# Causal attention and the ranked adapter in one stage, with the score blocks of two heads packed in PSUM banks

## Chip, cores and metric

The kernel runs on one core of a Trainium2 chip. The metric is the device time of one execution in microseconds (us). A core has TensorE for matrix products, VectorE, ScalarE and GpSimd for element work, and SyncE, which issues the transfers here; in rows of the profile they are PE, DVE, ACT, POOL and SP (SPq is SyncE's queue). Products land in eight PSUM banks of 128 partitions by 512 floats.

## What is computed

The program is two layers on x of 2 batches by 512 tokens by 512 features. The first (a Mamba2 mixer gated by a mixture of experts) is not touched. The second is, on a layernormed x:

```python
def _L1_attn_ref(x, wq, wk, wv, wo):            # 32 heads of 16, rotary q and k, causal
    scores = jnp.einsum('bnth,bnsh->bnts', q, k) * (1.0 / math.sqrt(h))
    scores = jnp.where(causal, scores, -jnp.inf)
    attn = jax.nn.softmax(scores, axis=-1)
    out = jnp.einsum('bnts,bnsh->bnth', attn, v)
    return jnp.einsum('btc,dc->btd', out, wo)
def _L1_ffn_ref(x, A, B, Wr):                   # the adapter: 64 experts of rank 16
    G = ...                                     # 64 gates a token, 16 of them not zero
    h = jnp.einsum('nd,krd->nkr', xf, A)
    out = jnp.einsum('nkr,kdr->nd', h * G[:, :, None], B) * SCALING
x = x + _L1_attn_ref(xn, ...) * _silu(_L1_ffn_ref(xn, ...))
```

The 64 x 16 rank rows of the adapter make 1024 columns, so its "down" product is 1024 x 512 by 512 x 1024 tokens and its "up" product the way back.

## The kernel before

The program is a row of stages, each a block of its own with its own SBUF and PSUM tensors and a barrier at its end: layernorm, a small projection, the mixer, the experts, layernorm again (`layernorm_phase`, "n1"), `qkv_phase`, `attention_phase`, `adapter_phase`. Within a stage each engine has one instruction list written out in the order of the Python loops, and semaphores between them; nothing is scheduled by a planner.

**Precision.** A float32 operand is split into a high and a low part of a type that TensorE takes fast, so a product of two is three matmuls (`matmul3`, lines 73 to 75). Queries and keys are split into three bf16 parts each, stacked in 96 rows (`KB`), and three more rows (to `KR` = 99) of the query stack `QS` take the negated row maxima in three bf16 parts against rows of the key stack `KS` that hold ones. So the product of the 99 rows is the score less its row's maximum, and the exponential can follow it directly.

**Attention** (`attention_phase`) goes in `NU` = 16 units of `HU` = 4 heads, eight units for each batch. A head's 512 queries by 512 keys are four blocks of 128 rows, of which the causal half is made: 128, 256, 384 and 512 columns. For each unit w:
- `maxima`: TensorE makes queries by keys (line 2028) into `p1` (three banks, one block each), VectorE adds a causal mask and takes each row's maximum in one operation (line 2247, each followed by a read of its accumulator).
- `turn_maxima`: four transposes (line 2035) put the maxima in rows; ScalarE negates and copies them twice (2117, 2118), GpSimd and ScalarE make the second and third part (2211, 2122, 2213), and `maxima_rows` on SyncE copies three rows into `QS` (1981).
- `scores`: TensorE makes keys by queries (2046) and adds the mask by a product of it with the identity (2047) into `p2` (three banks); ScalarE's `weigh` takes the exponential (2136) into `PT`.
- `values`: one unit later TensorE multiplies `PT` with the values, four heads at once in four column groups (2055), which also gives the denominators (a column of ones); ScalarE copies the result to `oT` (2142).
- `pack`: SyncE sends `oT` to memory and back (1989, 1993) so that two units fill 128 partitions; VectorE's `invert` takes reciprocals of the denominators (2257, four pieces a pair of units), GpSimd divides (2188), ScalarE and GpSimd split into `ons` (2149, 2193).
- `output`: `ons` by `wo` (lines 73 to 75), for the first batch within unit 11 (`OUT0`), for the second at the end.

TensorE's order is written by hand: in unit v each step makes a maxima block of unit v + 2, then a score block of unit v, and in the second head's steps the values of unit v - 1. The loads of a unit's stacks (`load`, line 1968) are issued three units ahead, when the scores of the unit that held the buffer are made. GpSimd's memset (line 2217) puts the ones into `KS`.

**The adapter** (`adapter_phase`) then makes 16 `down` tiles of four steps, weighed by the gates on VectorE, split on ScalarE and GpSimd, and 8 `up` tiles of eight steps of three matmuls, each followed by ScalarE's gate (line 2410), a product and a sum on VectorE (2464, 2468) and a store.

Of the kernel before, what the change touches and what calls it, by code (L numbers as in the profile page):

```python
# [15 lines left out]
P = 128  # L16
# [25 lines left out]
PTW = sum(L - P * j for j in range(TH))  # L42
# [41 lines left out]
def layernorm_phase(nc, x_dram, xT, ident, x_res, tag, s_acc=None, ahead=None, ident_dram=None, xn_dram=None):  # L84
# [3 lines left out]
    with ExitStack() as ctx:  # L88
# [21 lines left out]
        xn_kept = sem("xn_kept")  # L110
# [10 lines left out]
        def _(sp):  # L121
# [1758 lines left out]
def attention_phase(nc, q_stack, k_stack, V1, w_o, mask_dram, maskT_dram, ident, s_acc, g_dram, g_ranks, rows_dram):  # L1880
# [5 lines left out]
    with ExitStack() as ctx:  # L1886
        sb = lambda n, s, d=F32: ctx.enter_context(nc.sbuf_tensor(f"at_{n}", s, d))
        sem = phase_semaphores(nc, ctx, "at")
# [3 lines left out]
        SB, PR = 4, 6  # L1892
        QS = [sb(f"QS{i}", [KR, HU, L], BF16) for i in range(SB)]
        KS = [sb(f"KS{i}", [KR, HU, L], BF16) for i in range(SB)]
        wo_in = sb("wo_in", [P, 2, DM])
        wo = [sb(f"wo{i}", [P, KD, DM], F32R) for i in range(2)]
        mask = sb("mask", [P, L])
        maskf = sb("maskf", [P, P])
        maskT = sb("maskT", [P, P], BF16)
        identb = sb("identb", [P, P], BF16)  # L1900
        junk = sb("junk", [P, 2, L], BF16)
        mx = sb("mx", [P, 2, TH, HU])
        nm = sb("nm", [HU, L])
        nr = sb("nr", [HU, L])
        nparts = sb("nparts", [HU, 3, L], BF16)
        PT = sb("PT", [P, PR, PTW])
# [3 lines left out]
        rden = sb("rden", [P, L])  # L1910
        on = sb("on", [P, L])
# [3 lines left out]
        po = ctx.enter_context(nc.psum_tensor("at_po", [P, 512], F32))  # L1915
        px = ctx.enter_context(nc.psum_tensor("at_px", [P, 512], F32))
        ldc, ld_wo, const_d, wh_d, wl_d = sem("ldc"), [sem("ld_wo0"), sem("ld_wo1")], sem("const_d"), sem("wh_d"), sem("wl_d")
        ldq = [sem(f"ldq{i}") for i in range(SB)]
        ldm = [sem(f"ldm{i}") for i in range(SB)]
        s1, mx_d, mt, nm_d, nr_d, np1_d, np2_d, np3_d, s2, ex_d, pv, oT_d, on_d, oh_d, ol_d, fo, f_d = (sem(n) for n in (  # L1920
            "s1", "mx_d", "mt", "nm_d", "nr_d", "np1_d", "np2_d", "np3_d", "s2", "ex_d", "pv", "oT_d", "on_d", "oh_d",
            "ol_d", "fo", "f_d"))
        spread = sem("spread")
        bounced = [sem("bounced0"), sem("bounced1")]
        GP = NU
        ont_d, oht_d, olt_d = sem("ont_d"), sem("oht_d"), sem("olt_d")
        tile = lambda t: slice(t * P, (t + 1) * P)
        rden_d, rows_d = sem("rden_d"), sem("rows_d")
        packed = [sem("packed0"), sem("packed1")]
        block = ctx.enter_context(nc.Block())  # L1930
        UT = HU * TH
        off = [sum(L - P * i for i in range(j)) for j in range(TH)]


# [3 lines left out]
        px_order = [("m", 0)]  # L1938
        for v in range(NU):
            if v + 1 < NU:  # L1940
                px_order.append(("m", v + 1))
            if v == OUT0:
                px_order += [("o", i) for i in range(TH)]
        px_order.append(("o", TT - 1))
        last_bank = [p1[:, i, :] for i in range(3)] + [px[:]]
        out_bank = lambda i: px[:] if i < TH else last_bank[i - TH]

        def px_free(eng, use):

# [658 lines left out]
```

## Time and profile before

| | |
|---|---|
| time, median of 3 runs | 1582.66 us (1582.29 to 1584.23) |
| time of the profiled execution | 1581.51 us |
| its span from the first to the last instruction | 1579.7 us |
| mean granted TensorE clock | 0.957 |
| busy: TensorE, VectorE | 1434.6 us (91%), 1148.4 us (73%) |
| busy: GpSimd, ScalarE | 778.6 us (49%), 655.3 us (41%) |
| attention stage | about 1244 to 1480 us |
| adapter stage | about 1480 to 1579.7 us |

The page's busy shares are means over stages with different limits. TensorE's busy time counts pipelined products that overlap, so an order of time with the starts of its instructions says more than its share. The granted clock is given as a share of full speed: 1.00 is 2.4 GHz and 0.50 is 1.2 GHz.

### The profile page before, as it was taken

Reading aid. Unit: us, or ns where it says so; the run is one execution under the profiler, and the core shown is the slowest. Engines: PE = TensorE matmul, PEld = TensorE weight load, DVE = VectorE, ACT = ScalarE, POOL = GpSimd, SP = SyncE. Lnnn points to the kernel's source line nnn. Section 1 sums busy time; section 2 is a strip of 40 time slices with the busy share of each in tenths; the row PEclk is TensorE's granted clock in tenths of the full one; section 3 lists DMA queues with packets and bytes.
Section 4 is the critical chain, followed back from the end, with each engine's and each line's share of the span. In section 5 each row is a group of like instructions: output and inputs, shape, how many; then the busy total and the mean of one; then the engine's idle time right before and its main releaser. Section 6 shows DMA issues by size and latency. Waiting matters only on the chain. (4 is left out here: it accounts for less than half of the span.)

```text
span 1579.7 us, 25937 instructions
## 1 busy us (share of the span) xinstructions
PE 1434.6 (91%) x8280; PEld 1071.3 (68%) x8280; DVE 1148.4 (73%) x1885; ACT 655.3 (41%) x1230; POOL 778.6 (49%) x641
## 2 busy tenths in 40 slices
PE   4799999999999999999999989998389779899698
PEld 3578877788788777877887767776256433344487
DVE  5797898988978988889889763554688667754132
ACT  4344334433444334334443223552434167757321
POOL 3167567666666676666665623224463223323412
PEclk8899999999999999999999999999599789999799
DMA  5242333324333333233322154994345334431431
GB/s 182 81 134 94 94 108 121 100 74 118 119 101 95 106 111 99 88 113 105 114 93 81 41 195 136 388 357 147 137 137 198 89 102 144 147 115 72 136 108 47
DMA packets 90099, 198.54 MB, mean 126 GB/s; under 512 B 13281, under 2 KB 27425, under 8 KB 89633
## 3 DMA queue, kind: packets, MB, share of 16 engines
q1 hardware_dynamic: 86256, 185.20, 35.9%
q0 software_dynamic: 3760, 12.32, 2.5%
q8 instruction: 41, 0.67, 0.2%
q14 instruction: 42, 0.34, 0.1%
HBM read 167.39 MB, written 34.10 MB: 128 GB/s over the span
## 5 line engine op out<-in xcount | busy, mean ns | idle before, releaser
L925 DVE SCALAR_TENSOR_TENSOR ss_cv<-ss_pp,ss_cpar,ss_cv 128x511 f32<-128x511 f32 (+2 forms) x288 | 214.3, 746 | 26.6 <-ACT ss_cv L775 19.3
L945 DVE TENSOR_TENSOR_SCAN ss_Lm<-ss_daz,ss_id 128x1024 f32<-128x1024 f32 x64 | 198.7, 3104 | 0.4
L73 PE MATMUL ss_pp<-xT,wx 128*128 128x512 f32 x384 | 159.1, 414 | 13.7 <-PEq L62 8.9
L2247 DVE CUSTOM_DVE_ANT_0 at_junk<-at_p,at_mask 128x128 bf16<-128x128 f32 (+3 forms) x256 | 113.5, 483 | 65.7 <-PE at_p L2028 53.4
L74 PE MATMUL ss_pp<-xT,wx 128*128 128x512 f32 x384 | 150.8, 393 | 0.0
L75 PE MATMUL ss_pp<-xT,wx 128*128 128x512 f32 x384 | 150.5, 392 | 0.0
L1093 POOL TENSOR_TENSOR ss_CD<-ss_din,ss_Cc 128x1024 f32<-128x1024 f32 x48 | 120.0, 2500 | 20.3 <-ACT ss_Cc L795 20.3
L1120 POOL TENSOR_TENSOR ss_rstd<-ss_var,ss_half 128x1 f32<-128x1 f32 x64 | 67.5, 1055 | 115.1 <-DVE ss_var L1004 114.6
L2136 ACT ACTIVATE at_PT<-at_p 128x512 f32<-128x512 f32 (+3 forms) x256 | 98.2, 434 | 47.0 <-PE at_p L2047 44.9
L1107 POOL TENSOR_TENSOR ss_z<-ss_zf,ss_z 128x512 fp32r<-128x512 f32 x64 | 102.6, 1604 | 28.7 <-ACT ss_z L841 28.7
L73 PE MATMUL ss_pt<-ss_wo,ss_z 128*128 128x512 f32 x256 | 108.0, 422 | 2.3 <-POOL ss_z L1107 2.3
L775 ACT ACTIVATE ss_cv<-ss_pp,ss_cpar 128x512 f32<-128x512 f32 x96 | 74.1, 772 | 83.8 <-PE ss_pp L75 83.8
L689 PE MATMUL ss_py<-ss_M,ss_xdt 128*64 128x128 f32 x1024 | 101.9, 281 | 1.0 <-DVE ss_M L965 1.0
L73 PE MATMUL ss_pp<-xT,wg 128*128 128x512 f32 x256 | 102.7, 401 | 0.0
L75 PE MATMUL ss_pt<-ss_wo,ss_z 128*128 128x512 f32 x256 | 101.3, 396 | 0.0
L74 PE MATMUL ss_pt<-ss_wo,ss_z 128*128 128x512 f32 x256 | 101.1, 395 | 0.0
L73 PEld LDWEIGHTS ss_pp<-xT,wx 128*128 128x128 f32 x384 | 72.3, 188 | 42.0 <-issue 18.5
L2028 PE MATMUL at_p<-at_KS,at_QS 96*128 96x128 bf16 (+3 forms) x256 | 81.1, 334 | 21.6 <-DMA at_KS<-k_stack 14.3
L75 PE MATMUL ss_pp<-xT,wg 128*128 128x512 f32 x256 | 100.5, 392 | 0.0
L74 PE MATMUL ss_pp<-xT,wg 128*128 128x512 f32 x256 | 100.0, 390 | 0.0
L689 PEld LDWEIGHTS ss_py<-ss_M,ss_xdt 128*64 128x64 f32 x1024 | 67.2, 136 | 43.7 <-issue 31.8
L835 ACT ACTIVATE ss_ysq<-ss_y 128x512 f32<-128x512 f32 x64 | 39.9, 624 | 116.3 <-PE ss_py L709 66.5
(344 smaller groups left out, 3717.4 us busy)
## 6 DMA issues: line engine op xcount, KB each, us to landing
ss_daz<-daz_dram SPq DMA_DIRECT2D x64, 512.0 KB, 3.8
ss_stage<-w_pieces SPq DMA_DIRECT2D x102, 256.0 KB, 2.7
ss_din<-din_dram SPq DMA_DIRECT2D x48, 512.0 KB, 5.4
mo_raw_gu<-w_gu SPq DMA_DIRECT2D x34, 512.0 KB, 5.4
mo_raw_dn<-w_dn SPq DMA_DIRECT2D x35, 256.0 KB, 7.0
y_dram<-x SPq DMA_DIRECT2D x31, 256.0 KB, 6.0
at_QS<-q_stack SPq DMA_DIRECT2D x16, 384.0 KB, 4.9
at_KS<-k_stack SPq DMA_DIRECT2D x16, 384.0 KB, 8.0
```

The costliest lines, as they stand in the source:

```text
L73: pe.matmul(out, lhs[0], rhs[0], start=start, stop=False)
L74: pe.matmul(out, lhs[0], rhs[1], start=False, stop=False)
L75: return pe.matmul(out, lhs[1], rhs[0], start=False, stop=stop)
L689: last = pe.matmul(dst, xdt[:, j, h * PH:(h + 1) * PH], M[:, j % 2, h, :], start=True, stop=(j == 0))
L775: act.activation(cv[:, m % 2, :], pp[:, m % 2, :], ACT.Identity, scale=cpar[:, m, KC - 1:KC], bias=cpar[:, m, KC:KC + 1]).then_inc(acc, 1)
L925: dve.scalar_tensor_tensor(cv[:, m % 2, i:], pp[:, m % 2, :L - i], cpar[:, m, KC - 1 - i:KC - i], cv[:, m % 2, i:], ALU.mult, ALU.add).the ...
L945: dve.tensor_tensor_scan(Lm[:, j % 2, :], daz[:, j % 2, :], id8[:].rearrange("p h t -> p (h t)"), 0.0, ALU.mult, ALU.add).then_inc(scan, 1)
L1093: pool.tensor_tensor(CD[:, q], din[:, q], Cc[:, b, j * P:(j + 1) * P].unsqueeze(1).to_broadcast([P, HG, P]), ALU.mult).then_inc(cd_d, 1)
L1107: pool.tensor_tensor(z[1][:, j % 2], zf[:], z[0][:, j % 2].bitcast(F32), ALU.subtract).then_inc(zl_d, 1)
L2028: pe.matmul(p1[:, n % 3, 0:(i + 1) * P], QS[q][0:KB, h, i * P:(i + 1) * P], KS[q][0:KB, h, 0:(i + 1) * P], start=True, stop=True).then_inc ...
L2136: act.activation(PT[:, k % PR, off[j]:off[j] + w], p2[:, n % 3, 0:w], ACT.Exp, scale=HD ** -0.5).then_inc(ex_d, 1)
L2247: dve.tensor_tensor_reduce(junk[:, n % 2, 0:c], p1[:, n % 3, 0:c], mask[:, L - c:L], 1.0, NEG, ALU.add, ALU.max, mx[:, w % 2, i, h:h + 1]) ...
```

## The change

The two stages become one, `final_phase`, whose names begin with `fi_`; the rest of the program keeps its code, but for one copy in the layernorm stage.

- **Packed banks.** A unit of four heads has ten bank steps instead of sixteen blocks. `bank(s)` says which blocks (head, columns) share a bank of 512 columns: 512 of one head, 384 + 128 of one head, or 256 + 256 of two. `p1` and `p2` have two banks each, and the two that are free become `ph`, the banks of the down products.
- **Maxima.** The mask is added on TensorE (new line 2118) as for the scores. VectorE's `reduce` takes one plain maximum of a bank (2435): over all 512 columns, over two halves, or over four quarters where `combine` (2440, 2441) joins three of them. GpSimd's `maxima_parts` splits the maxima as columns, on [128 x 16], with four operations; the turn is four bf16 products by the identity (2125), which give all 12 rows at once, and ScalarE copies them once (`keep_rows`). The rows of `KS` that stood at ones are now -1.
- **Down products.** Two are made ahead of the first scores; down product n = v + 2 is dealt in four steps into unit v (`fill`). Outputs of the first batch are dealt into units 11 and 12. The adapter's loads, splits and gates have places in the units (`load_in`, `split_in`, `gates`).
- **End.** Up products and the last outputs stand alternately after the last values; the tensors that they need overlay `PT`, `x1`, `V1` and `s_acc`. Since `x1` is overlaid, it is kept in memory (`x1_dram`) by the layernorm stage and read again at the end.
- **Start.** The rows of -1 are set by one VectorE memset (2485), ahead of the cast of the masks for which TensorE waits.

```diff
@@ final_phase: constants and the packing
+        QK = sb("QK", [P, SB, 2, HU, L], BF16)
-        p1 = ctx.enter_context(nc.psum_tensor("at_p1", [P, 3, 512], F32))
-        p2 = ctx.enter_context(nc.psum_tensor("at_p2", [P, 3, 512], F32))
+        p1 = ctx.enter_context(nc.psum_tensor("fi_p1", [P, 2, 512], F32))
+        p2 = ctx.enter_context(nc.psum_tensor("fi_p2", [P, 2, 512], F32))
+        ph = ctx.enter_context(nc.psum_tensor("fi_ph", [P, 2, 512], F32))
...
+        def bank(s):
+
+            h = 2 * (s // 5)
+            return [[(h, 0)], [(h + 1, 0)], [(h, 1), (h, 3)], [(h + 1, 1), (h + 1, 3)], [(h, 2), (h + 1, 2)]][s % 5]
...
+        split_in = {0: (2,), 2: (3,), 4: (4,), 6: (5,), 8: (6, 7), 9: (8, 9), 10: (10, 11)}
+        load_in = {0: (3, 4), 1: (5,), 3: (6,), 5: (7,), 7: (8,), 9: (9, 10), 10: (11, 12), 11: (13, 14), 14: (15, 16, 17), 15: (18, 19)}
...
+        fill = {v: [("d", v + 2)] for v in range(NU - 2)}
+        for i in range(TH):
+            fill[OUT0 + i // 2].append(("o", i))
+        weigh_late = (OUT0 + 2, OUT0 + 3)
@@ SyncE
             for v in range(NU):
                 if v + 3 < NU:
                     load(v + 3)
+                if v + 3 < N:
+                    if (v + 3) % 2:
+                        if (v + 5) // 2 < KT:
+                            ranks((v + 5) // 2)
+                if v < 1:
+                    gates(2)
+                if v + 3 < N:
+                    gates(v + 3)
+                for n in load_in.get(v, ()):
+                    piece(n)
                 if v + 1 < NU:
                     maxima_rows(v + 1)
                 if v:
                     pack(v - 1)
@@ TensorE
+            def maxima(w, s):
+
+                q, n = w % SB, BK * w + s
...
+                if n >= 2:
+                    pe.wait_ge(mx_d, n - 1)
+                at = 0
+                for h, j in bank(s):
+                    i, c = TH - 1 - j, L - j * P
+                    pe.matmul(p1[:, n % 2, at:at + c], QS[q][0:KB, h, tile(i)], KS[q][0:KB, h, 0:c], start=True, stop=False)
+                    at += c
+                    last = pe.matmul(p1[:, n % 2, at - P:at], identb[:], maskb[:, 0, :], start=False, stop=True)
+                last.then_inc(s1, 1)
...
+            pe.wait_ge(const_d, 2)
             for w in range(2):
+                for s in range(BK):
+                    maxima(w, s)
+                    if w == 1 and s == 5:
                         turn_maxima(0)
+                    if s % 2 and s < 2 * KD:
+                        down(w, s // 2)
+            pe.wait_ge(rows_d, 1)
             for v in range(NU):
+                steps = [(f, u, k) for f, u in fill.get(v, ()) for k in range(KD)]
+                if v == NU - 1:
+                    steps = [("o", i, k) for k in range(2) for i in range(TH, TT)]
+                for s in range(BK):
+                    if v + 2 < NU:
+                        maxima(v + 2, s)
+                    if s == 4 and v + 1 < NU:
+                        turn_maxima(v + 1)
+                    scores(v, s)
+                    if 1 <= s <= TH and v:
+                        values(v - 1, s - 1)
+                    for f, u, k in steps[s * len(steps) // BK:(s + 1) * len(steps) // BK]:
+                        down(u, k) if f == "d" else output(u, k)
+            for j in range(TH):
+                values(NU - 1, j)
+            up(0)
+            for i in range(TH, TT):
+                output(i, 2)
+            up(1)
+            for i in range(TH, TT):
+                output(i, 3)
+            for i in range(2, TT):
+                up(i)
@@ ScalarE
+                    if s == 5 and v + 1 < NU:
+                        keep_rows(v + 1)
@@ VectorE
+                dve.tensor_reduce(dst, src, AX.X, ALU.max).then_inc(mx_d, 1)
...
+            dve.tensor_copy(identb[:], ident[:]).then_inc(const_d, 1)
+            dve.memset(QK[KB:KR, :, 1], -1.0).then_inc(rows_d, 1)
+            dve.wait_ge(ldc, 16)
+            dve.tensor_copy(maskb[:], mask_in[:]).then_inc(const_d, 1)
@@ layernorm_phase, SyncE
+            if x1_dram is not None:
+                for i in range(TT):
+                    sp.wait_ge(x_done, i + 1)
+                    sp.dma_start(x1_dram[i * P:(i + 1) * P, :], xt[:, i, :]).then_inc(x_kept, 16)
+                sp.wait_ge(x_kept, 16 * TT)
```

In a steady unit of before TensorE's list reads as follows where values are dealt in (each row is a product with its output, its inputs and the output's shape; `at_p` is `p1` or `p2`, and x4 are the four heads).

```order
L2028 MATMUL at_p<-at_KS,at_QS 128x128
L2046 MATMUL at_p<-at_QS,at_KS 128x512
L2047 MATMUL at_p<-at_maskT,at_identb 128x128
L2055 MATMUL at_po<-at_PT,V 32x512 x4
L2028 MATMUL at_p<-at_KS,at_QS 128x256
L2046 MATMUL at_p<-at_QS,at_KS 128x384
L2047 MATMUL at_p<-at_maskT,at_identb 128x128
L2055 MATMUL at_po<-at_PT,V 32x384 x4
L2028 MATMUL at_p<-at_KS,at_QS 128x384
L2046 MATMUL at_p<-at_QS,at_KS 128x256
L2047 MATMUL at_p<-at_maskT,at_identb 128x128
L2055 MATMUL at_po<-at_PT,V 32x256 x4
```

The same place of the changed kernel, the steps of the values' second product: two blocks and two masks make one bank of maxima (2116, 2118), two and two one bank of scores (2139, 2140), and a step of a down product follows (72 to 74).

```order
L2116 MATMUL fi_p<-fi_QK 128x384
L2118 MATMUL fi_p<-fi_maskb,fi_identb 128x128
L2116 MATMUL fi_p<-fi_QK 128x128
L2118 MATMUL fi_p<-fi_maskb,fi_identb 128x128
L2139 MATMUL fi_p<-fi_QK 128x384
L2140 MATMUL fi_p<-fi_maskb,fi_identb 128x128
L2139 MATMUL fi_p<-fi_QK 128x128
L2140 MATMUL fi_p<-fi_maskb,fi_identb 128x128
L2151 MATMUL fi_po<-fi_PT,V 32x384 x4
L72 MATMUL fi_ph<-xT,fi_wa 128x512
L73 MATMUL fi_ph<-xT,fi_wa 128x512
L74 MATMUL fi_ph<-xT,fi_wa 128x512
```

Where each score had one mask and one value group behind it, a bank now has two, the maxima have masks of their own, and three matmuls of 512 columns stand before the next step.

VectorE's list in an odd unit of before, around the first of the reciprocals of a pair (ISA is the masked maximum of a block and the read of its accumulator):

```order
L2257 RECIPROCAL at_rden<-at_den 128x128
L2247 ISA at_junk,at_mx<-at_p,at_mask 128x128
L2247 ISA at_mx 128x1
L2247 ISA at_junk,at_mx<-at_p,at_mask 128x256
L2247 ISA at_mx 128x1
L2247 ISA at_junk,at_mx<-at_p,at_mask 128x384
L2247 ISA at_mx 128x1
L2247 ISA at_junk,at_mx<-at_p,at_mask 128x512
L2247 ISA at_mx 128x1
L2257 RECIPROCAL at_rden<-at_den 128x128
```

And of the changed kernel, from an odd unit's start (2447 weighs a down product with its gates, 2435 are the ten reductions, 2454 the four reciprocals):

```order
L2447 TENSOR_TENSOR x<-fi_ph,fi_gb 128x512
L2435 TENSOR_REDUCE fi_mx<-fi_p 128x1 x2
L2435 TENSOR_REDUCE fi_blk<-fi_p 128x4 x2
L2454 RECIPROCAL fi_den<-fi_den 128x128
L2435 TENSOR_REDUCE fi_mx<-fi_p 128x2
L2435 TENSOR_REDUCE fi_mx<-fi_p 128x1
L2454 RECIPROCAL fi_den<-fi_den 128x128
L2435 TENSOR_REDUCE fi_mx<-fi_p 128x1
L2435 TENSOR_REDUCE fi_blk<-fi_p 128x4
L2454 RECIPROCAL fi_den<-fi_den 128x128
L2435 TENSOR_REDUCE fi_blk<-fi_p 128x4
L2435 TENSOR_REDUCE fi_mx<-fi_p 128x2
```

Sixteen masked maxima with a read each have become ten reductions, the reciprocals stand between them from the fourth on, and a weighing begins the unit. At the start of the stage the memset has come to VectorE's list, ahead of the cast of the masks:

```order
L2484 CAST fi_identb<-ident 128x128
L2485 MEMSET fi_QK 3x4x2048
L2487 CAST fi_maskb<-fi_mask_in 128x256
L2435 TENSOR_REDUCE fi_mx<-fi_p 128x1 x2
L2435 TENSOR_REDUCE fi_blk<-fi_p 128x4 x2
L2435 TENSOR_REDUCE fi_mx<-fi_p 128x2
```

SyncE's list over one unit of before (stacks, maxima rows, the way of the numerators and denominators, ranks of the gates):

```order
L1968 DMA at_QS<-q_stack 96x2048
L1968 DMA at_KS<-k_stack 96x2048
L1981 DMA at_QS<-at_nparts 1x4x512 x3
L1989 DMA rows_dram<-at_oT 128x512
L1993 DMA at_num<-rows_dram 64x1x512
L1993 DMA at_den<-rows_dram 64x1x512
L2013 DMA g_ranks<-g_dram 64x1x1024
```

And over one of the changed kernel, where a load of gates (2034) and one of a weight piece (2020), each with its wait, stand ahead of the maxima rows:

```order
L2010 DMA fi_QK<-q_stack 96x2048
L2010 DMA fi_QK<-k_stack 96x2048
L2034 DMA fi_gb<-g_ranks 128x512
L2020 DMA fi_stage<-w_ab 128x512
L2040 DMA fi_QK<-fi_nparts 1x4x512 x3
L2047 DMA rows_dram<-fi_oT 128x512
L2051 DMA fi_num<-rows_dram 64x1x512
L2051 DMA fi_den<-rows_dram 64x1x512
```

## Rows read from the trace of the kernel before

**Rows 1.** Windows: us, busy PE PEld DVE ACT POOL, granted clock, DMA share, GB/s.

```profile
1316.60:1327.30 10.70, 9.54 (x87) 4.50 (x85) 8.61 (x37) 8.09 (x22) 5.51 (x5) 1.00 0.49 148
...
1272.00:1274.00 2.00, 2.00 (x10) 0.95 (x9) 1.42 (x7) 1.58 (x5) 1.15 (x1) 0.50 0.00 0
1302.00:1304.00 2.00, 2.00 (x10) 1.16 (x10) 0.43 (x2) 0.60 (x1) 0.00 (x0) 0.50 0.05 7
1490.00:1492.00 2.00, 2.00 (x11) 1.64 (x10) 0.69 (x1) 1.29 (x3) 2.00 (x3) 1.00 0.00 0
```

**Rows 2.** Tile at_p on TensorE: ns shortest/mean/longest, first and last start.

```profile
L2028 PE MATMUL at_p<-at_KS,at_QS x256: 216/326/634, 1250.8 to 1437.4; 96*128 96x128 bf16 x64, 96*128 96x384 bf16 x64
...
L2046 PE MATMUL at_p<-at_QS,at_KS x256: 219/326/634, 1268.5 to 1459.7; 99*128 99x512 bf16 x64, 99*128 99x256 bf16 x64
```

**Rows 3.** Order of time, TensorE in one unit: start us, us, line, shapes, count.

```profile
1332.84 0.23 PE L2028 MATMUL at_p<-at_KS,at_QS 96*128 96x128 bf16 x1
...
1333.13 0.22 PE L2047 MATMUL at_p<-at_maskT,at_identb 128*128 128x128 bf16 x1
1333.19 0.27 PE L2028 MATMUL at_p<-at_KS,at_QS 96*128 96x256 bf16 x1
...
1339.78 0.22 PE L2047 MATMUL at_p<-at_maskT,at_identb 128*128 128x128 bf16 x1
1339.93 1.06 PE L2055 MATMUL at_po<-at_PT,V 128*32 128x512 f32 x8
1340.93 0.28 PE L2028 MATMUL at_p<-at_KS,at_QS 96*128 96x256 bf16 x1
...
1341.37 0.85 PE L2055 MATMUL at_po<-at_PT,V 128*32 128x384 f32 x8
```

**Rows 4.** Order of time, TensorE in unit 11 around a dealt output step.

```profile
1402.45 0.50 PE L73 MATMUL at_px<-at_wo,at_on 128*128 128x512 f32 x1
...
1403.24 0.23 PE L2028 MATMUL at_p<-at_KS,at_QS 96*128 96x128 bf16 x1
```

**Rows 5.** VectorE's groups by form, 1050 to 1580 us: busy us, mean ns, waits.

```profile
L2247 DVE CUSTOM_DVE_ANT_0 at_junk<-at_p,at_mask 128x512 bf16<-128x512 f32 x64 | 44.0, 687 | 9.1 <-PE at_p L2028 8.9
...
L2257 DVE RECIPROCAL at_rden<-at_den 128x128 f32<-128x128 f32 x32 | 29.4, 937 | 27.8 <-DMA at_den<-rows_dram 27.6 <-issue 0.2
...
L1871 DVE TENSOR_REDUCE qk_sm<-qk_tk 128x8 f32<-128x512 f32 x1 | 0.7, 686 | 0.0
```

**Rows 6.** Order of time around 1297; last, a wait of 1268:1460: us, count, longest.

```profile
1292.16 0.43 SPq L1968 DMA_DIRECT2D at_KS<-k_stack  x1
1294.35 1.87 SPq L1981 DMA_DIRECT2D at_QS<-at_nparts  x3
...
1301.33 0.23 PE L2028 MATMUL at_p<-at_KS,at_QS 96*128 96x128 bf16 x1 [3.63 <-DMA at_KS<-k_stack]
...
1301.89 0.61 PE L2046 MATMUL at_p<-at_QS,at_KS 99*128 99x512 bf16 x1 [0.33 <-DMA at_QS<-at_nparts]
...
PE at_p L2046 <- DMA at_QS<-at_nparts: 5.3, 8, 2.7
```

**Rows 7.** GpSimd's memsets (line 2217): ns shortest/mean/longest, first and last start.

```profile
L2217 POOL MEMSET at_KS<- x4: 1799/1800/1801, 1245.0 to 1250.2; 3x2048 bf16 x4
```

**Rows 8.** Order of time from the last values to the last gate.

```profile
1460.66 2.36 PE L2055 MATMUL at_po<-at_PT,V 128*32 128x512 f32 x32
...
1474.21 0.80 PE L73 MATMUL at_p<-at_wo,at_on 128*128 128x512 f32 x1 [8.20 <-POOL at_on L2204]
...
1485.62 0.79 PE L73 MATMUL ad_ph<-xT,ad_w 128*128 128x512 f32 x1 [6.18 <-POOL ad_w L2431]
...
1571.75 0.39 PE L73 MATMUL ad_pf<-ad_w,ad_hs 128*128 128x512 f32 x1
...
1573.79 0.39 PE L73 MATMUL ad_pf<-ad_w,ad_hs 128*128 128x512 f32 x1
1574.67 0.60 ACT L2410 ACTIVATE ad_ga<-ad_pf 128x512 f32<-128x512 f32 x1 [4.84 <-PE ad_pf L75]
```

More of the change, by code:

```diff
@@ L41 @@
 TH = L // P
-PTW = sum(L - P * j for j in range(TH))
 RUNS = (3, 2, 1)
@@ L1959, in _ @@
+        out_bank = {i: (p1[:, i % 2, :], ph[:, i % 2, :])[i // 2 % 2] for i in range(TH, TT)}
+        up_bank = [px[:], p2[:, 0, :], p2[:, 1, :], po[:]]
         @block.sync
@@ L2075, in output, with up @@
                 if k == KD - 1:
                     last.then_inc(fo, 1)
+            def up(i):
+                b = i // TH
+                if i == 0:
+                    pe.wait_ge(np_d, NU)
+                elif i < 3:
+                    pe.wait_ge(ex_d, BK * NU)
+                elif i == 3:
+                    pe.wait_ge(oT_d, NU)
+                else:
+                    pe.wait_ge(ga_d, i - 3)
+                for k in range(KT):
+                    if i % TH == 0:
+                        pe.wait_ge(hl_d[b], k + 1)
+                    if i == 0:
+                        pe.wait_ge(bl_d, k + 1)
+                    last = matmul3(pe, up_bank[i % 4], hs(b, k, i % TH), both(wb, slice(None), k), k == 0, k == KT - 1)
+                last.then_inc(fp, 1)
@@ L2086, in _ @@
+            pe.wait_ge(rows_d, 1)
             for v in range(NU):
-                for h in range(HU):
-                    for i in range(TH):
-                        if v + 2 < NU:
-                            maxima(v + 2, h, i)
-                        if h == 0 and i == 1 and v + 1 < NU:
-                            turn_maxima(v + 1)
-                        scores(v, h, i)
-                        if h == 1 and v:
-                            values(v - 1, i)
-                        if v == OUT0 and h:
-                            output(h - 1, i)
-                        if v == NU - 1 and i >= 2:
-                            output(TH + h, i - 2)
@@ L2142, in copy_values, with split_high @@
                 act.activation(oT[:, v % 2, :], po[:], ACT.Copy).then_inc(oT_d, 1)
+            def split_high(n):
+                kind, k = pieces[n]
+                act.wait_ge(ldp[n % RING], 16 * (n // RING + 1))
+                if kind == "a" and k >= 2:
+                    act.wait_ge(hp, NB * (k - 1))
+                if kind == "o":
+                    act.wait_ge(pv, UB)
+                act.activation(target(0, n), stage[:, n % RING, :], ACT.Copy).then_inc(wh_d, 1)
             def high(p):
@@ L2177, in _, with split_low @@
                 copy_output(i)
+            for i in range(2, TT):
+                gate(i)
         @block.gpsimd
         def _(pool):
+            def split_low(n):
+                pool.wait_ge(wh_d, n + 1)
+                pool.tensor_tensor(target(1, n), stage[:, n % RING, :], target(0, n).bitcast(F32), ALU.subtract).then_inc(wl_d, 1)
             def divide(p):
-                pool.wait_ge(rden_d, HU * (p + 1))
-                for i in range(2):
-                    pool.wait_ge(packed[i], 16 * 2 * (p + 1))
@@ new lines, in _ @@
+            weigh(0)
+            for v in range(NU):
+                if v < NU - 1 and v + 1 not in weigh_late:
+                    weigh(v + 1)
+                for s in range(BK):
+                    if v + 2 < NU:
+                        reduce(v + 2, s)
+                    if s == 5 and v + 2 in weigh_late:
+                        weigh(v + 2)
+                    if v % 2 and v >= 3 and s in (3, 5, 7, 9):
+                        invert((v - 3) // 2, (s - 3) // 2)
+                if v + 2 < NU:
+                    combine(v + 2)
+                if v == NU - 2:
+                    for k in range(KT // 2):
+                        split_b(k)
+                if v == NU - 1:
+                    for k in range(KT // 2, KT):
+                        split_b(k)
```

696 lines of the change are left out of this document (309 added, 387 removed).

## The prediction

> **What bounds the kernel now.** I read the windows by stage first, then the order of time of one unit on TensorE, then the waits. Attention runs in sixteen units of four heads; its first product starts at 1250.8 and its first score product at 1268.5 [rows 2]; the adapter's products start at 1485.62 and the last gate at 1574.67 [rows 8]. A unit takes 10.70 us, in which VectorE is busy 8.61, ScalarE 8.09, GpSimd 5.51 [rows 1]: none of the three fills it. TensorE's 9.54 is no measure, since its pipelined products overlap; its starts are. A maxima product, a score product and a mask product start 0.35 us apart in all (1332.84 to 1333.19), sixteen such triples make 5.6. The four value groups shrink by 128 columns each: 1.06 and 0.85 by their rows, so 0.64 and 0.43, each some 0.06 less from start to start (1339.93 to 1340.93), 2.7 in all; and each starts 0.15 after its mask where a maxima product starts 0.06 after it, 0.4 more [rows 3]. With four short transposes TensorE has some 9 us of work in a unit and waits for the rest. The waits name VectorE's reductions and two transfers: the maxima rows, 5.3 us in 8 waits, and the stacked keys, whose load was issued at 1292.16 and let TensorE start only at 1301.33 [rows 6]. After the last value product at 1460.66 the remaining 119 us to the end of the span (1579.7) are outputs that wait for the last pair, a phase change, and 384 dense products.
>
> **What the change adds and removes in a unit.** The maxima bank gets its mask on TensorE: sixteen more mask products of 0.06 are 1.0 us, so maxima and scores take 5.6 + 1.0 = 6.5. Value products stay, 3.1. The turn of the maxima becomes four bf16 products, at most 0.3. One down product (four steps of three matmuls) is dealt between the scores: such a step, put between a score and a maxima product, took 1402.45 to 1403.24 = 0.79 [rows 4], four are 3.2. Sum on TensorE: 6.5 + 3.1 + 0.3 + 3.2 = **13.1 us**.
>
> VectorE does ten 512-column reductions instead of sixteen of 128 to 512 with an accumulator read each. No reduction out of PSUM of this kind ran; the row of a 512-column reduction says 0.69, the old operation on 512 out of PSUM 0.69 [rows 5]. Ten are at most 6.9; the weighing, on as many columns, is 0.69 and the combination, on 16 and 4, taken as 0.5: 8.1 in even units. Odd units add four reciprocals of 0.94: 11.9. Both lie under 13.1, but in an odd unit's steps 5 to 9 TensorE asks for a reduction every 0.65 us, or 1.45 with a down step, and with two banks runs only one step ahead. From step 5 to the third step of the next unit VectorE needs 5 reductions, 3 reciprocals, the combination, a weighing and one reduction, 8.1 us by durations, about 7 if each hides its last 0.1 behind the next; TensorE wants it after 7.2. That is 0 to 1 us in every second unit: 0.3 a unit.
>
> ScalarE exponentiates the same columns in ten instructions rather than sixteen and copies one block of maxima instead of three, so its gate and split copies fit in. GpSimd's four small operations replace two on 512 columns. Neither is last.
>
> Next the maxima rows, which the next unit's first scores wait for. The turn stands before the scores of step 4, ScalarE copies the rows after step 5's exponential, SP issues three transfers (1.87 us [rows 6]). With TensorE's steps summed, step 5 starts 8.2 us into the unit; 0.65 of products, two ScalarE instructions of 0.6 (a 512-column one takes 0.60 [rows 8]) and 1.9 of issue give 11.9, so that with 1.5 us to land the rows are there at 13.4, when TensorE, after one maxima product, asks at 13.1 + 0.3. Nothing to spare. Waits for these rows cost 5.3 us over sixteen units before, 0.3 a unit. While TensorE waits for rows VectorE catches up, so both together are 0.6, no less than none and no more than 1.9 (a unit of 15). I take **13.7 us a unit**.
>
> SP's round stays hidden: rows, the bounce of the numerators and the loads take it some 8 us of 13.7, and the key load, then issued at the end of a unit, has a whole unit before it is wanted; it took 9 at its worst [rows 6]. The new waits in that queue (gates for a weighing, pieces for a split) ask for work that is done early in the unit, and the rows behind them are copied only after its middle, so they are not held.
>
> **Start.** TensorE now waits for the masks, and VectorE makes a memset of 8,192 bf16 columns before it casts them. The nearest row is GpSimd's, 1.80 us for 2,048 from 1245.0 [rows 7]: 7.2 in all; sixteen VectorE operations of 512 would be 11.0 [rows 5]; packed fourfold it were 2. I take 8, so TensorE starts at 1253.5 with two casts, 2.7 later than now. The Trainium skill ("VectorE: DVE Perf Modes", section "Zero memsets can be issued as uint32 (trn2)") says that a memset takes one cycle per element whatever the type, an estimate of 8.5 us at its 0.96 GHz, so that the sum would end 0.5 later; it speaks against packing, and no run here shows it for VectorE yet.
>
> Two units of masked maxima (6.5) and eight down steps (6.3) follow. The granted clock was 0.50 (1.2 GHz) here until about 1274 [rows 1]; the adapter's dense products, begun at 1485.62, had 1.00 by 1490 [rows 1, 8]. At half speed for 4.4 us they lose 2.2. VectorE's pace in steps without a down product and the first rows' way add some 3. First scores: 1253.5 + 12.8 + 2.2 + 3.0 = 1271.5, against 1268.5.
>
> **End.** Of the adapter's 384 products only the 192 of the up half remain, 0.227 apart (1571.75 to 1573.79 for nine [rows 8]) = 43.6. They also cover the last pair's bounce, division and split, which before left TensorE empty: the last values (2.4), two up tiles and twelve output products (13.6) lie before the first product that needs it. Before, that one came at 1474.21, 13.5 after the last values began at 1460.66 [rows 8], so the cover is 2.5 us longer than what it hides; without the up tiles 11 us of it would show. A phase change and its first loads go too. The copy of x1 to memory runs in the layernorm stage, while that stage still splits and transposes; uncovered its 2 MB would be at most 49 us at the pace of the slowest 384 KB in rows 6 (9.2), so the cover counts, and it is there: the stores start with the first tiles, and what reads them comes at the program's end.
>
> **Sum** against the profile's span: first scores 1271.5; unit 0, without values, 10.0; units 1 to 13, 178.1; sixteen output steps in units 11 and 12, 12.6; unit 14, which ends with its rows, 9.5; unit 15, 3.3 + 3.1 + eight output steps 6.3 = 12.7; values 2.4; up 43.6; 24 output products 5.4; drain, gate, product, sum and store 5.3 as now. That is 1551.1, 28.6 less than 1579.7. That execution took 1581.51 in all, 1.2 under the median of 1582.66; from the median I get **1554 us**. A change under 0.2%, 3 us, can't be told from none.
>
> **Rivals.** *Dense:* nothing of the 0.6 is lost and the memset is short: 13 x 0.6 = 7.8 and some 3 less, 1543. For it: where TensorE waits are short and the clock stays at 1.00 [rows 1]. Against: the rows have no slack.
>
> *Loose:* hand-overs of two banks, where there were three, cost 1 us a unit more: 1567. For it: each bank is handed over and back ten times a unit. Against: TensorE has more work in a step than its readers.
>
> *Late rows (slower):* the rows queue behind keys, ranks, gates and pieces. Issued at 1294.35 they let the scores start at 1301.89, 5.7 after the last issue [rows 6]; were it so in each unit, the unit would be 11.9 + 5.7 - 0.3 = 17.3 and the time 1554 + 13 x 3.6 = 1601. It decides against the change from 15.9 a unit, 4.3 us to land. Against: that load was 2 us old at the issue, now it is some 6 us old.
>
> *Half clock (slower):* after the hole in which that load held TensorE the granted clock was 0.50 (1302 to 1304), while through the shorter waits of a unit it stayed at 1.00 [rows 1]. If waits on two banks brought it down, each such unit would cost 13.1 more, and three undo the change (1593). The Trainium skill ("TensorE: Matmul & The Clock Gate", section "A second HAM failure mode: psum-queue depth-cycling") tells of a kernel whose cycling through PSUM banks made the clock swing; by that rule this is the case to fear, and the 10.70 us unit with its waits on two to three banks at clock 1.00 doesn't show it.
>
> *Nothing:* the down products lengthen attention by what the adapter loses, 1580 to 1586.
>
> **Chances.** Forecast 0.53, dense 0.20, loose 0.13: faster 0.86. Nothing 0.03. Late rows 0.08 and half clock 0.03: slower 0.11. The range 1540 to 1574 takes in dense with a clock that rises at once, and loose with a unit of 15; nothing and both slower cases stay outside, 0.14, and little below.
>
> **What would show it.** The steady unit, between two copies of the values, is 13 to 14.5 us; TensorE's waits in it name the maxima rows or VectorE's reductions, each under 1 us; the granted clock is 1.00 from unit 1 to the end; the memset takes 7 to 9 us and the first product comes near 1253.5; no gap stands between the last value product and the last up product. It is wrong if the unit is over 15, if scores wait for rows in most units, if the start or the end shows a gap of several us, or if the clock falls.

## The result, and the profile after

The changed kernel takes **1556.67 us** (median of 4 runs, 1556.16 to 1558.34) against 1583.45 for the one before (4 runs); the ratio is 0.9831, interval 0.9814 to 0.9848. Forecast were 1554 us and a range of 1540 to 1574. The profiled execution took 1558.34 with a span of 1556.5.

The stretches of the span, from the first maxima product, the first score product, the last value products and the end (before: [rows 2, 8]):

| stretch | before | after | difference |
|---|---|---|---|
| start to the first maxima product | 1250.8 | 1259.0 | +8.2 |
| to the first scores (after: with two down products) | 17.7 | 17.8 | +0.1 |
| to the last values (after: with fourteen) | 192.2 | 222.4 | +30.2 |
| to the end of the span | 119.0 | 57.3 | -61.7 |
| span | 1579.7 | 1556.5 | -23.2 |

The page's busy times, to stand beside the table of before:

```profile
PE 1438.2 (92%) x8536; PEld 1077.0 (69%) x8536; DVE 1160.4 (75%) x1582; ACT 624.5 (40%) x1094; POOL 741.8 (48%) x661
```

They hardly moved, so they don't tell where the 23 us went; the stretches do. The adapter's down half and the empty stretches behind attention are gone (61.7 us), and attention pays half of that back. First two rows of the score tile on TensorE (ns shortest, mean, longest; first and last start), then windows of two units, each from one copy of the values to the next (us, busy PE, PEld, DVE, ACT, POOL, granted clock, DMA share, GB/s):

```profile
L2116 PE MATMUL fi_p<-fi_QK x256: 219/331/634, 1259.0 to 1471.8; 96*128 96x384 bf16 x64, 96*128 96x512 bf16 x32, 96*128 96x256 bf16 x32
L2139 PE MATMUL fi_p<-fi_QK x256: 218/318/634, 1276.8 to 1498.2; 99*128 99x384 bf16 x64, 99*128 99x512 bf16 x32, 99*128 99x256 bf16 x32
```

```profile
1298.37:1311.48 13.11, 13.11 (x113) 7.23 (x112) 7.55 (x14) 6.63 (x14) 0.83 (x4) 1.00 0.50 148
1311.48:1324.90 13.42, 12.89 (x112) 6.91 (x111) 7.95 (x14) 7.14 (x14) 2.06 (x5) 1.00 0.51 137
```

A unit of before took 10.70 us with TensorE waiting in it [rows 1], and 11.98 in the mean of nine, longer waits included (from the copy that starts at 1294.72 to the one at 1402.58). Now it takes 13.35 in the mean of nine (from 1298.37 to 1418.52), and in the first of these two TensorE is busy for the whole window. Between 1276.8 and 1470 its waits in the changed kernel are three groups (us in all, times, longest):

```profile
PE fi_p L2116 <- DVE fi_mx L2435: 2.9, 6, 1.3
PE fi_p L2139 <- DMA fi_QK<-fi_nparts: 0.6, 1, 0.6
PE fi_p L2116 <- DVE fi_blk L2435: 0.4, 1, 0.4
```

The kernel before waited 5.3 us for the maxima rows [rows 6] and 6.9 for keys, between 1268 and 1460:

```profile
PE at_p L2028 <- DMA at_KS<-k_stack: 6.9, 5, 3.6
```

Up to 1470 less than 4 us of waits are left. Behind that, unit 14 has neither maxima nor a down product between its scores, and TensorE waited there for ScalarE's exponentials; the last of these waits ended at 1482.7, and from 1483.0 to 1489.9 the granted clock was 0.50, into unit 15:

```profile
PE fi_p L2139 <- ACT fi_PT L2265: 2.5, 4, 0.9
```

```profile
1485.00:1490.00 5.00, 5.00 (x23) 1.59 (x23) 0.00 (x0) 1.74 (x4) 1.82 (x2) 0.51 0.36 105
```

The kernel before was at 0.50 for longer: until 1274.2, for 10.2 us within its units (1301.5 to 1308.3 and 1383.4 to 1386.8) and for 17.1 behind them (1468.7 to 1479.0 and 1482.4 to 1489.2), the changed one until 1264.6 and in those 6.9 us. So a part of the gain is likely the clock's; no run takes it apart.

VectorE's groups by form in the changed kernel:

```profile
L2435 DVE TENSOR_REDUCE fi_blk<-fi_p 128x4 f32<-128x512 f32 x64 | 43.7, 684 | 39.9 <-PE fi_p L2118 39.8
L2435 DVE TENSOR_REDUCE fi_mx<-fi_p 128x1 f32<-128x512 f32 x64 | 41.7, 679 | 23.3 <-PE fi_p L2118 23.1
L2454 DVE RECIPROCAL fi_den<-fi_den 128x128 f32<-128x128 f32 x32 | 29.4, 936 | 16.8 <-DMA fi_den<-rows_dram 16.8
```

A reduction out of PSUM takes 0.68 in these forms, as the row of one out of SBUF had it [rows 5]. In these two groups VectorE waited 63 us for TensorE; TensorE waited 3.3 for reductions. The start, in order of time:

```profile
1248.76 0.23 DVE L2484 CAST fi_identb<-ident 128x128 bf16<-128x128 f32 x1 [4.06 <-PEq L61]
...
1250.75 6.88 DVE L2485 MEMSET fi_QK<- 3x8192 bf16 x1 [1.76 <-issue]
...
1257.57 1.26 POOL L2351 TENSOR_TENSOR fi_wa<-fi_stage,fi_wa 128x512 fp32r<-128x512 f32 x1 [44.03 <-ACT fi_wa L2281]
1257.67 1.32 DVE L2487 CAST fi_maskb<-fi_mask_in 128x256 bf16<-128x256 f32 x1
...
1259.04 0.61 PE L2116 MATMUL fi_p<-fi_QK 96*128 96x512 bf16 x1 [11.89 <-DVE fi_maskb L2487]
```

And the end, from the last values over the first up product and the first output that needs the last pair to the last gate; no wait stands ahead of any of them on TensorE, where before two of 8.20 and 6.18 us stood [rows 8]:

```profile
1499.17 2.36 PE L2151 MATMUL fi_po<-fi_PT,V 128*32 128x512 f32 x32
1501.46 0.50 PE L72 MATMUL fi_px<-xT,fi_hs_high 128*128 128x512 f32 x1
...
1515.21 0.39 PE L72 MATMUL fi_p<-fi_wo,fi_on 128*128 128x512 f32 x1
...
1551.17 0.60 ACT L2306 ACTIVATE fi_PT<-fi_po 128x512 f32<-128x512 f32 x1 [4.84 <-PE fi_po L74]
```

### The profile page after: what moved, and what is told of

It is laid out like the page before. It is cut to its first block and busy times, and to the rows that moved or that the text cites. A ratio compares the mean times of both kernels' runs of the same rounds, so it can differ in the third digit from the quotient of the medians.

```text
span 1556.5 us, 25593 instructions
## 1 busy us (share of the span) xinstructions
PE 1438.2 (92%) x8536; PEld 1077.0 (69%) x8536; DVE 1160.4 (75%) x1582; ACT 624.5 (40%) x1094; POOL 741.8 (48%) x661
## 5 line engine op out<-in xcount | busy, mean ns | idle before, releaser
L2265 ACT ACTIVATE fi_PT<-fi_p 128x512 f32<-128x512 f32 x160 | 93.6, 592 | 102.5 <-PE fi_p L2140 101.9
L72 PEld LDWEIGHTS ss_pp<-xT,wx 128*128 128x128 f32 x384 | 72.5, 189 | 41.8 <-issue 18.7
L2435 DVE TENSOR_REDUCE fi_mx<-fi_p 128x1 f32<-128x512 f32 (+1 forms) x96 | 63.2, 679 | 32.3 <-PE fi_p L2118 32.1
L74 PEld LDWEIGHTS ss_pp<-xT,wx 128*128 128x128 f32 x384 | 72.5, 189 | 16.8
```

The lines of the kernel that those rows point to most:

```text
L72: pe.matmul(out, lhs[0], rhs[0], start=start, stop=False)
L74: return pe.matmul(out, lhs[1], rhs[0], start=False, stop=stop)
L2265: act.activation(PT[:, k % 3, s % 5 * L:(s % 5 + 1) * L], p2[:, n % 2, :], ACT.Exp, scale=HD ** -0.5).then_inc(ex_d, 1)
L2435: dve.tensor_reduce(dst, src, AX.X, ALU.max).then_inc(mx_d, 1)
```

## The experiments

The kernel before ran beside each batch, with medians of 1583.98, 1587.17 and 1587.65, so ratios to it are compared, and a difference in us is that of ratios times 1583.45. The theory under test is the prediction's: TensorE's own work sets the unit, the up products cover the end, and VectorE's list sets the start. The rival is that hand-overs, rows or loads set them.

**The cover of the end.** The up products stand behind all outputs:

```diff
-            up(0)
-            for i in range(TH, TT):
-                output(i, 2)
-            up(1)
-            for i in range(TH, TT):
-                output(i, 3)
-            for i in range(2, TT):
+            for k in range(2, KD):
+                for i in range(TH, TT):
+                    output(i, k)
+            for i in range(TT):
                 up(i)
```

> The up products stand behind all outputs, so nothing covers the way of the last pair. Theory (the cover is worth what stood in it): the first output product that needs the last pair starts near 1514 and the fourth near 1517, then come 43.6 us of up products: 10 us later than now, and some 2 more if the clock falls in the gap, 1566 to 1569. Rival (the ScalarE and VectorE splits for the up products, not the last pair, held the end): no change to +3.

Measured: 1569.38, ratio 0.9913 (0.9894 to 0.9932), 13.0 us more than the changed kernel's 0.9831. Its order of time shows both gaps, and the window the clock:

```profile
1503.88 0.50 PE L72 MATMUL fi_p<-fi_wo,fi_on 128*128 128x512 f32 x1 [2.58 <-POOL fi_on L2358]
...
1513.98 0.79 PE L72 MATMUL fi_p<-fi_wo,fi_on 128*128 128x512 f32 x1 [7.07 <-POOL fi_on L2367]
```

```profile
1510.00:1515.00 5.00, 1.02 (x2) 0.83 (x3) 3.78 (x5) 0.93 (x3) 2.39 (x6) 0.50 0.33 106
1515.00:1520.00 5.00, 5.00 (x13) 3.75 (x12) 2.91 (x4) 1.59 (x2) 2.35 (x3) 0.51 0.00 0
```

9.7 us of waits, and twelve products at half clock behind them, 0.43 apart instead of 0.23, another 2.4: the cover is worth what the theory says.

**The unit.** Of each dealt down product one step of four is left:

```diff
-                last = matmul3(pe, ph[:, at % 2, :], both(wa, slice(None), i % 2, tile(k)),
-                               both(xT, slice(None), k, slice(b * L, (b + 1) * L)), k == 0, k == KD - 1)
+                if n < 2 or k == KD - 1:
+                    last = matmul3(pe, ph[:, at % 2, :], both(wa, slice(None), i % 2, tile(k)),
+                                   both(xT, slice(None), k, slice(b * L, (b + 1) * L)), k == 0 or n >= 2, k == KD - 1)
```

> The fourteen dealt down products are left with one of their four steps (three quarters of their work is left out). Theory (TensorE's own work is the unit): three steps of 0.79 less, a unit of 11.0 where VectorE allows it; VectorE needs up to 11.9 in odd units, so 11.0 to 11.9 in the mean, and 20 to 33 us less in all: 1524 to 1537. Rival (the hand-overs of two banks or the maxima rows hold the unit near 13): less than 6 us, 1551 or more.

Measured: 1543.51, ratio 0.9749 (0.9731 to 0.9767), 13.0 us less: between the two. Units were 11.24 to 15.66, 12.89 in the mean, and TensorE's waits from 1293 to 1410 say why:

```profile
PE fi_p L2139 <- DMA fi_QK<-fi_nparts: 7.3, 4, 2.8
PE fi_p L2116 <- DVE fi_mx L2436: 4.8, 9, 1.2
```

The granted clock has a part too: it was 0.50 from 1310.2 to 1313.6 and from 1337.5 to 1340.9, each time behind a wait for the rows, and these stretches lie in the two longest units (14.89 and 15.66). 42 steps taken out, 33 us at 0.79 each, gave back 13. Next, the same with the turn before step 2 and the rows' copy after step 3 (`s == 4` to `s == 2`, `s == 5` to `s == 3`):

> As the run with a quarter of the dealt down products (three quarters of them left out), and the turn of the maxima before the scores of step 2 instead of step 4, the rows' copy after step 3. In that run the units took 11.2 to 15.7 us, 12.9 in the mean, and TensorE's longest waits named the maxima rows, 7.6 us in 5. Theory (with little work on TensorE the rows are the bound): units of 11 to 12, 9 to 18 us less than that run's 1543.5: 1525 to 1535. Rival (VectorE's reductions or the two banks hold them): 1540 or more.

Measured: 1540.59, ratio 0.9694 (0.9677 to 0.971), another 8.7 us less. In plain us that is the rival's figure, but this batch's kernel before was 3 us slower; 0.9694 of 1583.45 is 1535.0, the edge of the theory's. Units were 12.11 in the mean, and the waits of 1297 to 1407 are

```profile
PE fi_p L2116 <- DVE fi_mx L2436: 6.2, 11, 1.4
PE fi_p L2139 <- DMA fi_QK<-fi_nparts: 3.6, 4, 1.9
```

Both have a part: with little work on TensorE the rows are the first limit, and with the rows earlier VectorE's reductions are the larger wait. With the down products in, both are small (0.6 and 3.3 us in the changed kernel, above). How near the rows are, the opposite edit tells (`s == 4` to `s == 6`, `s == 5` to `s == 7` in the changed kernel):

> The turn of the maxima stands before the scores of step 6 instead of step 4, and ScalarE's copy of the rows after step 7, so the rows leave some 3 us later in each unit. Theory (the rows have no slack: in the unit read, the last of the three transfers was issued by 1393.4 and the scores that need them began at 1394.7): a unit of 15.5 to 16.5 instead of 13.35, 28 to 40 us in all, 1585 to 1597. Rival (several us of slack): no change, 1556 to 1560.

Measured: 1574.14, ratio 0.9918 (0.9897 to 0.994), 13.8 us more; units 14.71 in the mean. Each of nine units waits, 11.4 us in all:

```profile
PE fi_p L2139 <- DMA fi_QK<-fi_nparts: 11.4, 9, 1.3
```

Its order of time, SyncE's three transfers and the scores that need them:

```profile
1400.11 1.89 SPq L2040 DMA_DIRECT2D fi_QK<-fi_nparts  x3
...
1403.14 0.39 PE L2139 MATMUL fi_p<-fi_QK 99*128 99x512 bf16 x1 [1.27 <-DMA fi_QK<-fi_nparts]
```

From the first issue to the scores are 3.0 us. In the changed kernel the rows issued at 1391.48 were thus there at 1394.5, and the scores began at 1394.73: 0.2 us of slack. The theory's mechanism holds, its size was off because the edit moved the rows by 1.9 us against the copy of the values (the copy of the rows starts 0.96 behind it, before it 0.95 ahead), not by 3; 1.9 less the wait of 1.3 leaves 0.6 of slack by this way of reading.

**The start.** The rows of -1 by GpSimd:

```diff
-            dve.memset(QK[KB:KR, :, 1], -1.0).then_inc(rows_d, 1)
+            for q in range(SB):
+                pool.memset(KS[q][KB:KR, :, :], -1.0).then_inc(rows_d, 1)
+            pool.wait_ge(rows_d, SB)
```

> The rows of -1 are set by four memsets of GpSimd instead of VectorE's one, so the cast of the masks no longer stands behind 6.88 us of memset. Theory (the start waits for VectorE's list): the masks' load, issued at 1249.60, took 4.8 us to land and the cast 1.32, so TensorE starts some 7 us after the stage's first transfer instead of 10.3, 3.2 us earlier; its first down step then waits for the split of the first weight piece, which was done at 1258.8, so that only 1.2 to 3.2 us are left in the end: 1553.5 to 1555.5. Rival (the loads hold the start anyway): no change, 1556.7.

Measured: 1557.91, ratio 0.9831 (0.9815 to 0.9847), no change. The theory held at its place and not at the end: TensorE began 7.3 us behind the stage's first transfer instead of 10.3, which was 2.2 us earlier in the span, the units of the steady part were 1.8 to 2.1 earlier, and the last outputs then waited for the last pair.

```profile
1249.55 7.12 POOL L2393 MEMSET fi_QK<- 3x2048 bf16 x4 [36.29 <-POOLq L61]
1249.59 1.84 DVE L2487 CAST fi_identb<-ident 128x128 bf16<-128x128 f32 x1 [4.06 <-PEq L61]
...
1256.88 0.61 PE L2116 MATMUL fi_p<-fi_QK 96*128 96x512 bf16 x1 [8.92 <-DVE fi_maskb L2489]
...
1513.67 0.50 PE L72 MATMUL fi_p<-fi_wo,fi_on 128*128 128x512 f32 x1 [0.43 <-POOL fi_on L2370]
...
1516.24 0.50 PE L72 MATMUL fi_ph<-fi_wo,fi_on 128*128 128x512 f32 x1 [0.77 <-POOL fi_on L2370]
```

The earlier start is not what made them wait, since it moves the last values and the up tiles alike. The write of the last values to memory took 4.1 us here and 2.6 in the changed kernel's profile; in the changed kernel measured once more (the control below, with nothing moved) it took 4.5, and the same outputs waited 1.5:

```profile
1518.51 0.50 PE L72 MATMUL fi_p<-fi_wo,fi_on 128*128 128x512 f32 x1 [0.75 <-POOL fi_on L2370]
...
1521.08 0.50 PE L72 MATMUL fi_ph<-fi_wo,fi_on 128*128 128x512 f32 x1 [0.77 <-POOL fi_on L2370]
```

A third up tile was put ahead of the last outputs (`up(2)` behind `up(1)`) in that kernel:

> The run with the rows set by GpSimd, and a third up tile ahead of the last outputs. In that run every unit was 1.9 to 2.1 us earlier than in the changed kernel, but the last values' way back from memory took 4.1 us for the write instead of 2.6, and the last outputs waited 1.2 us for it. Theory (the cover of two up tiles had no slack, so what the start gained was lost there): 2 us less than the changed kernel, 1554 to 1555. Rival (the start gains nothing that the end keeps, whatever the cover): 1556 to 1558.

Measured: 1560.67, ratio 0.9824 (0.9808 to 0.984), 1.1 us less than the changed kernel and within the intervals. No output waited in its profile, though the write took 4.2 us, but its first scores came at 1276.7, 1.8 later than in the run before. Its first down step waited 1.7 us for the split of the first weight piece (0.3 there), the clock rose at about 1265 with products begun at 1256.7, where the run before had it at about 1262, and from 1278.9 to 1282.3 it was 0.50 again. From the stage's first transfer to the first copy of the values, the run before took 47.0 us, this one and the two below with the rows by GpSimd 49.9 to 50.4, and the changed kernel, its control and three more runs with VectorE's memset 47.8 to 49.6. So one profile of four keeps at unit 1 what the start gains.

**The copy of x1**, alone in the kernel before (the lines of the change in the layernorm stage):

> The kernel before with nothing but the copy of x1 to memory added in the layernorm stage. In the changed kernel the stage of queries, keys and values, whose code is the same, ended 3.5 us later against the layernorm's end than before. Theory A (the copy's transfers reach into it): the slip shows here too, 1586 to 1588. Theory B (the slip varies from run to run and has nothing to do with the copy): 1582 to 1585, and the stage's length in the profile falls either way.

Measured: 1584.16 against 1583.98, ratio 1.0004 (0.9993 to 1.0014): no cost in all, as theory B has it, though the stage was 3.1 us longer in its profile. The last batch took the copy out of the layernorm stage (same transfers, issued in the later stage), and put the edits together:

> The changed kernel once more, as the control for the three runs beside it: 1554 to 1560, ratio 0.983 to the kernel before. The stage of queries, keys and values took 108 to 109 us in eight of the nine profiles with the copy of x1 in the layernorm stage and 105.2 in one, against 105.1 in the one profile without it: theory A (the copy does it) expects 108 to 109 again, theory B (chance) either.

> The copy of x1 to memory is issued in the stage of queries, keys and values, behind its other stores, where the transfer engines are idle, instead of in the layernorm stage. Theory A (the copy's transfers make the first part of that stage 3 us longer): the stage takes 105 us and the time falls by 3, 1552 to 1555 beside a control of 1557. Theory B (chance): no difference to the control beyond 1 us.

> The copy of x1 in the later stage, the rows by GpSimd and a third up tile ahead of the last outputs. Theory (each of the three keeps what its stage showed: 3, 2 of the start, and no wait of the last outputs): 4 to 5 us below the control, 1552 to 1553. Rival (the starts' gains are within what the stages ahead vary by): less than 2 us below it.

Measured: control 1559.83, ratio 0.9832 (0.9813 to 0.985); copy moved 1560.29, 0.9833 (0.9819 to 0.9847); all three 1558.56, 0.9829 (0.9809 to 0.9848). No difference. The stage, from its predecessor's last transpose to the last copy of the gates, took 109.8 us in the control, 107.9 with the copy moved, and 105.0 with the copy at that same place in the third. With the copy there once more (the run of four edits below) it took 107.9, and with the copy in the layernorm stage 105.2 in the run of the later turn: so neither the copy nor its place is shown to set it.

**The reciprocals**, in the changed kernel and on top of the three edits:

```diff
-                    if v % 2 and v >= 3 and s in (3, 5, 7, 9):
-                        invert((v - 3) // 2, (s - 3) // 2)
+                    if v % 2 and v >= 3 and s in ((3, 5, 7, 9) if v == NU - 1 else (7, 9)):
+                        invert((v - 3) // 2, (s - 3) // 2 if v == NU - 1 else (s - 7) // 2)
+                    if v % 2 == 0 and v >= 4 and s in (1, 3):
+                        invert((v - 4) // 2, 2 + (s - 1) // 2)
```

> Of a pair's four reciprocals two stand in the odd unit (steps 7 and 9) and two in the next even unit (steps 1 and 3), with the high part moved from step 2 to step 6 there. Odd units took 13.43 to 13.78 us, even ones 13.1, and TensorE's rare waits in them name reductions. Theory (VectorE's reciprocals cost these 0.3 to 0.7 in five odd units): 1.5 to 3 us less, 1554 to 1555. Rival (what an odd unit loses is spread over both): no change within 1 us.

> The run before with the spread reciprocals as well. Units took 13.30 with them and 13.35 without, so theory (odd units lose what even ones win): within 1 us of the run without. Rival (reductions are late for the reciprocals): 2 us or more below it.

Measured: 1557.03, ratio 0.9811 (0.9797 to 0.9824), and 1556.82, ratio 0.9801 (0.9777 to 0.9825), in each case the lowest of its batch among the kernels that do all the work: 3.2 us below the changed kernel and 4.9 below its control by ratio, with intervals that still overlap. The units say 13.30 and 13.29: 0.05 less each, under 1 us in all, so the size that the first theory gave the odd units isn't there. What the edit takes away shows in the run of three edits without it, where a slow way through memory held VectorE's list at its first reciprocal, with the reductions behind it:

```profile
1323.00 0.95 DVE L2457 RECIPROCAL fi_den<-fi_den 128x128 f32<-128x128 f32 x1 [3.66 <-DMA fi_den<-rows_dram]
...
1324.55 0.39 PE L2115 MATMUL fi_p<-fi_QK 96*128 96x512 bf16 x1 [2.01 <-DVE fi_mx L2438]
```

```profile
1325.00:1330.00 5.00, 5.00 (x32) 3.50 (x30) 4.25 (x8) 2.56 (x5) 0.00 (x0) 0.67 0.27 86
```

VectorE waited for denominators 4.8 us in 4 in the changed kernel's units (1297 to 1418), 7.0 in this one, and not at all with the reciprocals from step 7 on. The 3 to 5 us by ratio are not found there, though. From the first maxima product to the end of the span the first of the two took 297.1 us and the changed kernel 297.5, the second 298.5, its control 298.7 and the run of three edits, with the wait above, 301.6; the rest of the difference lies ahead of the first maxima product. So in the profiles the edit itself is worth under 1 us; that it saves some 3 where a way through memory is slow rests on one profile with it and one without. Of all versions that do the whole work the last, with the four edits, has the lowest ratio, and is not clear of the changed kernel.

## Why the prediction was right

- **The unit.** Forecast were 13.1 dense and 13.7 with waits. Of nine stretches from copy to copy four take 13.11 to 13.22 and five 13.42 to 13.78, 13.35 in the mean: the dense sum is met where nothing waits, and of the 0.6 less than half was lost, on reductions as said. (5.6 + 1.0 makes 6.6, not the 6.5 of the sum.)
- **No slack for the rows.** Right: 0.2 to 0.6 us, and the first limit when TensorE's work shrinks. The time to land was 1.1 us behind the last issue, not 1.5.
- **From the first scores to the first up product's start** the sum has 225.3 us (1496.8 less 1271.5), and measured are 224.7 (1501.46 less 1276.8). That they agree so well is in part luck, since terms that were off cancel: from first score product to first score product, units 1 to 10 took 134.0 us instead of 137.0, and units 11 and 12 38.1 instead of 40.0, but unit 0 took 11.4 instead of 10.0, and unit 15, to the last values, 15.4 instead of 12.7.
- **The clock** was to be 1.00 from unit 1 to the end, and a fall was named as a sign of being wrong. It was 0.50 from 1483.0 to 1489.9. The sum had ScalarE last nowhere, and in unit 14 TensorE waited 2.5 us for it; unit 15 holds most of what the fall cost.
- **The end.** 54.3 forecast, 55.0 measured. "11 us of it would show" without the cover was 9.7 of waits and 2.4 of clock. That the cover is "2.5 us longer than what it hides" was too much: GpSimd's four splits of the last pair ended at 1514.0, 1514.9, 1516.6 and 1517.5, and their outputs began at 1515.2, 1515.9, 1516.7 and 1517.5. The first had 1.2 us to spare and the last none, and with a slower write to memory they waited 1.2 to 1.5.
- **The start** was mis-sized, by 5.5 us, and is as large as the whole difference to the span forecast (1551.1 against 1556.5). 3.7 of it is that the stage began at 1248.7 instead of 1245.0, for which the sum had no term. The memset was 6.88, not 8, but a gap of 1.76 ahead of it had no term either, and the two casts took 0.23 and 1.32 where the sum left 0.5 for both. From the first product to the first scores: 18.0 forecast, 17.8 measured.
- **Rivals.** *Dense* holds in four stretches of nine; *loose* and *half clock* show nowhere in the changed kernel's steady units (the run with a quarter of the down products had the half clock in two of them, and the run of three edits in small: a stretch of 15.15 us with the wait of 2.01 in it, and one of 14.73 with the clock at 0.67 for a part of it). *Late rows* appeared only where rows were moved or TensorE's work taken out. *Nothing* is refuted: 42 steps, which would take 28.6 us in the adapter (126 products 0.227 apart), cost 13 in attention.
- The Trainium skill's estimate for the memset ("VectorE: DVE Perf Modes", section "Zero memsets can be issued as uint32 (trn2)"), 8.5 us, was further off than the rows: 0.84 ns a column measured, 0.88 on GpSimd [rows 7].

Open stays why the queries' stage varies between 105.0 and 109.8 us, and what the packed banks are worth alone: no run has them without the other parts of the change.

## What to carry to other kernels

Sum the starts on the engine that has most to do, unit by unit, and put other work into its waits only as long as the chains beside it (here rows that go over memory) are shorter than the fuller unit; then the next limit shows only when work is taken out again. A cover at the end is worth its own length plus the clock behind the gap, and it needs slack for the slowest way through memory (the write took 2.6 to 4.5 us here), not for the usual one. An instruction that waits for a transfer belongs in an engine's list as late as its reader allows, for everything behind it waits too.

## What the runs showed of the hardware

- A cast on VectorE runs into GpSimd. Alone, 128 columns took 0.23 us; beside GpSimd's memset 1.84. The cast of 256 columns for which TensorE waits began 0.10 behind GpSimd's split and ended 0.16 behind it, 1.32 long. In all six profiles in which that split ran on when the cast behind VectorE's memset began, the cast ended 0.15 to 0.16 behind the split, and took 0.49 to 1.32 us; in the two in which the split had ended it took 0.29 (here in the run without the cover):

```profile
1258.33 1.26 POOL L2348 TENSOR_TENSOR fi_wa<-fi_stage,fi_wa 128x512 fp32r<-128x512 f32 x1 [44.17 <-ACT fi_wa L2278]
...
1259.68 0.29 DVE L2484 CAST fi_maskb<-fi_mask_in 128x256 bf16<-128x256 f32 x1
```

The Trainium skill ("SBUF — State Buffer", section "Who interferes with whom") says that a cast may take a port pair shared with GpSimd, and that whichever instruction issues first keeps the pair to its end while the other is blocked; both cases agree.
- The second layernorm's last transpose, with the same code ahead of that stage in all fourteen profiles, began between 1133.1 and 1138.8, a spread larger than what most of these edits move; so an edit is read at its place first.
